# A gather ring of 60 edge tiles that steps address by registers, in a four-stage graph network

## The chip, the cores and the metric

One core of one Trainium2 chip runs the whole kernel in one launch. The metric is the device time of an execution in microseconds. A run of it is profiled as well; all rows below come from that one execution. The engines are called PE (TensorE, the matrix engine), DVE (VectorE), ACT (ScalarE), POOL (GpSimd) and SP (SyncE, which here only issues transfers). PE's clock has two levels, 1.2 and 2.4 GHz; a granted clock of 1.00 in a row is the upper.

## The reference, cut to what matters

A graph of 3125 nodes with 128 features each and 50000 edges, sorted by destination, goes through four stages in turn. `x = layernorm(x + stage(x))` closes each one.

```python
def L0(h, src, dst, e_w):                        # three such layers
    agg = segment_sum(e_w[:, None] * h[src], dst)
    out = agg / clip(segment_sum(e_w, dst), 1.0) @ w_neigh.T + h @ w_root.T + b_root
    return layernorm(relu(out)) 
def L1(x):
    ef = (relu(edge_attr @ We1 + be1) @ We2 + be2) * sigmoid(ts @ Wt + bt)
    msg = relu(concatenate([x[row], ef], 1) @ Wn1 + bn1) @ Wn2 + bn2
    return segment_sum(msg, col) + x
def L2(x):                                       # two such layers, 8 relations
    return segment_sum(einsum('ni,rio->nro', x, W)[src, etypes], dst) + x @ Wl + b
def L3(x):                                       # two such layers, 32 edge types, 8 heads
    a = einsum('ehd,ehd->eh', kT[src, :, etype], q[dst]) * pri / sqrt(16)
    hag = segment_sum(vT[src, :, etype] * edge_softmax(a, dst), dst)
    return layernorm(silu(typed_linear(hag, Wa)) * alpha + x * (1 - alpha))
```

What the change touches is common to all four: rows `x[src]` of a table in memory are fetched for every edge, and the edges' values are summed into their destination node.

## The kernel before

**Tiles, steps and quads.** The sorted edges form 391 tiles of 128. The nodes form 25 blocks of 128. A tile whose edges end in two node blocks is visited once for each, so the kernel walks over steps, not tiles: 391 + 24 visits, padded to STEPS = 416. Sixteen steps are a trip (26 trips), four are a quad (104 quads). A trip is the body of a loop on each engine but POOL, whose stream is written out.

**The eight gather passes.** In each pass POOL's `gathers` issues one indirect DMA a step (L364): 128 rows of the table, chosen by `idx_s[:, j]`, into slot `j % 16` of `G`, which has 16 slots. From the 17th step on, before each quad, it waits until the quad that used the slots before is done (semaphore `quad_done`). DVE's `onehots` builds for each step a 128x128 matrix that says which edge goes to which node of the block (L344; L348 with the edge weight in it). There are 8 such slots, two quads; quad n waits until quad n-2 is done. PE multiplies the one-hot by the gathered rows and sums into the node block in PSUM, whose column comes from a register, loaded 16 at a time (L373). Its lines are L554 (sum of weights) and L555. Its last matmul of a quad raises `quad_done`.

The passes, with names that the texts below use:

- the weight pass: layer 1 of L0, which also sums the weights (129 to 740 us)
- two edge passes: layers 2 and 3 of L0. Beside the aggregation, class `EdgeShare` works off half of L1's edge network each, two tiles a quad: PE L665 into half a PSUM bank, ACT L686 (relu), PE L646, DVE L718 (the mix with the time weight), PE L652 into the same half bank, ACT L697, and SP stores the result to `edge_part`
- the join pass: L1. SP loads one `edge_part` tile a step (the row number is loaded into a register first, L819), DVE adds it to the gathered rows (L836), ACT applies relu (L848), PE L864 and L866 sum
- two relation passes: the two layers of L2, on a table of 8 rows a node
- two score passes: L3, once a layer, on a table of 32 rows of 256 columns a node. PE transposes the one-hots (L1370), ACT copies them out of PSUM (L1359), PE multiplies them by the queries (L1381), DVE multiplies by the gathered keys (L1330) and reduces to one number a head (L1336). SP stores the second half of each gathered row, the values, to memory (L1314), one transfer a quad

Each score pass is followed, after the softmax, by a message phase, which has no gather: SP loads the values back (L1572), DVE builds the one-hots (L344) and weighs the values (L1581, into 8 slots), PE sums (L1598).

## Time and profile before

| | us |
|---|---|
| median of 3 runs | 7395.79 (7387.76 to 7396.11) |
| the profiled execution | 7397.54 |
| its span | 7395.8 |
| weight pass, 129 to 740 | 611 |
| edge passes, 808 to 1447 and 1518 to 2157 | 639 each |
| join pass, 2276 to 2923 | 647 |
| relation passes, 3010 to 3608 and 3666 to 4264 | 598 each |
| score passes, 4757 to 5390 and 6259 to 6891 | 633 and 632 |
| message phases, 5495 to 5668 and 6995 to 7170 | 173 and 175 |

A gather window runs from the pass's first gather to PE's end. What is not listed (tables, weights, the softmax between score and message, setup) makes up the rest of the span. An engine's idle time is put down to what released it: a line of another engine, a transfer, "issue" (nothing that the trace shows) or "remote" (an update of a semaphore that the trace pins to no instruction just before it). Busy times are of one engine; several are busy at once.

### The profile page before, as it was taken

To read this page: it belongs to the slowest core of one execution; us is meant where nothing else is said; L and a number is where in the kernel's file an instruction comes from. 1 tells how busy PE (TensorE), PEld (TensorE's weight loads), DVE (VectorE), ACT (ScalarE), POOL (GpSimd) and SP (SyncE) were. 2 spreads that over 40 slices of the span, in tenths; PEclk is the share of its full clock that TensorE was granted. 3 is DMA by queue.
4 is the path that set the end of the run, shared out by engine and by line. 5 is a ranking of instruction groups with operands and counts; after the bars stand their busy time and mean duration, and the time that the engine had idled before them with its cause. 6 is when DMAs were issued, how large, how long until landed. Compare 5 with 4: busy or idle time off the path is not lost. (4 is left out here: it accounts for less than half of the span.)

```text
span 7395.8 us, 67498 instructions
## 1 busy us (share of the span) xinstructions
PE 3789.5 (51%) x15969; PEld 2833.1 (38%) x15970; DVE 2292.9 (31%) x3665; ACT 841.5 (11%) x1350; POOL 3364.1 (45%) x3550
## 2 busy tenths in 40 slices
PE   3666577767765665644643334534335245334352
PEld 2565455545544555333333311233324122333242
DVE  5222222222232223111111143333275234333753
ACT  0000122222210111000100002200000023000001
POOL 2666466456634664466466611166601211666111
PEclk8555666666665555655655557666668577666685
DMA  1111234334322332311311127844424269444241
GB/s 41 45 45 44 67 97 99 80 81 98 98 65 68 86 86 69 104 46 46 105 47 46 47 90 303 337 131 131 132 64 129 79 267 375 130 131 132 61 137 41
DMA packets 605303, 791.23 MB, mean 107 GB/s; under 512 B 87515, under 2 KB 507345, under 8 KB 592409
## 3 DMA queue, kind: packets, MB, share of 16 engines
q1 hardware_dynamic: 477400, 497.64, 20.3%
q0 software_dynamic: 127808, 292.52, 15.0%
q8 instruction: 37, 0.61, 0.0%
q14 instruction: 58, 0.47, 0.0%
HBM read 433.80 MB, written 356.02 MB: 107 GB/s over the span
## 5 line engine op out<-in xcount | busy, mean ns | idle before, releaser
L364 POOL DMA_INDIRECT G<-table,idx_s x3328 | 3161.2, 950 | 2874.8 <-issue 910.7
L555 PE MATMUL ps<-G,onehot 128*128 128x128 f32 x4160 | 1192.1, 427 | 678.9 <-DVE onehot L344 487.8
L555 PEld LDWEIGHTS ps<-G,onehot 128*128 128x128 f32 x4160 | 920.0, 300 | 895.2 <-issue 894.2
L344 DVE TENSOR_TENSOR onehot<-ps,dl_s 128x512 f32<-128x512 f32 x312 | 212.4, 689 | 1109.3 <-remote 739.2
L1381 PE MATMUL ps<-arena 128*128 x1664 | 346.3, 374 | 333.3 <-ACT arena L1359 219.2
L1381 PEld LDWEIGHTS ps<-arena 128*128 128x128 f32 x1664 | 307.3, 276 | 374.6 <-issue 374.3
L1370 PE MATMUL ps<-ident,onehot 128*128 128x128 f32 x832 | 198.3, 384 | 435.9 <-issue 254.6
L1330 DVE TENSOR_TENSOR arena<-G,ps 128x512 f32<-128x512 f32 x208 | 142.6, 686 | 865.3 <-remote 687.1
L718 DVE SCALAR_TENSOR_TENSOR arena<-ps,vecs,arena 128x256 f32<-128x256 f32 x208 | 100.6, 483 | 950.7 <-ACT arena L697 517.0
L864 PEld LDWEIGHTS ps<-ones,onehot 128*128 128x128 f32 x832 | 222.1, 327 | 277.1 <-issue 277.1
L866 PE MATMUL ps<-onehot,arena 128*128 128x128 f32 x832 | 321.7, 490 | 0.0
L1370 PEld LDWEIGHTS ps<-ident,onehot 128*128 128x128 f32 x832 | 140.7, 199 | 468.4 <-issue 428.3
L864 PE MATMUL ps<-ones,onehot 128*128 128x1 f32 x832 | 192.8, 301 | 247.4 <-ACT arena L848 143.9
L344 DVE TENSOR_TENSOR onehot<-iota_row,dl_s 128x512 f32<-128x512 f32 x416 | 284.9, 685 | 107.0 <-PE ps L1598 79.9
L1106 POOL DMA_INDIRECT sorted_x<-Hn,pos_i x50 | 48.0, 960 | 591.4 <-POOLq L1631 576.8
L554 PEld LDWEIGHTS ps<-ones,onehot 128*128 128x128 f32 x832 | 222.9, 327 | 245.6 <-issue 244.9
L1287 DVE COPY arena<-ps 128x1024 f32<-128x1024 f32 x200 | 235.7, 1219 | 250.1 <-DMA table<-arena 230.7
L554 PE MATMUL ps<-ones,onehot 128*128 128x1 f32 x832 | 184.2, 291 | 231.6 <-DVE onehot L348 217.2
L652 PE MATMUL ps<-arena 128*128 128x128 f32 x832 | 221.6, 412 | 148.0 <-issue 103.7
L646 PE MATMUL ps<-arena 128*128 128x256 f32 x416 | 211.7, 605 | 162.4 <-ACT arena L686 114.0
L348 DVE TENSOR_SCALAR onehot<-ps,dl_s,w_s 128x128 f32<-128x128 f32 x416 | 138.9, 402 | 467.2 <-remote 359.5
L1598 PE MATMUL ps<-arena,onehot 128*128 128x128 f32 x1664 | 226.2, 284 | 109.4 <-DVE arena L1581 82.7
(287 smaller groups left out, 4601.7 us busy)
## 6 DMA issues: line engine op xcount, KB each, us to landing
table<-arena SPq DMA_DIRECT2D x100, 2048.0 KB
G<-table,idx_s POOLq DMA_INDIRECT x3328
values<-G SPq DMA_DIRECT2D x208, 256.0 KB
arena<-values SPq DMA_DIRECT2D x208, 256.0 KB
arena<-edge_times SPq DMA_DIRECT2D x208, 128.0 KB
edge_part<-arena SPq DMA_DIRECT2D x208, 128.0 KB
arena<-edge_part SPq DMA_DIRECT2D x416, 64.0 KB
table<-arena SPq DMA_DIRECT2D x50, 512.0 KB
```

Of the source, the lines that this page charges most:

```text
L344: is_dst = dve.tensor_tensor(onehot[:, 4 * (q % 2):4 * (q % 2) + 4, :], iota.unsqueeze(1).to_broadcast([P, 4, P]), dl_s[:, ds(j, 4)].unsqu ...
L364: pool.indirect_dma_start(G[:, j % U, 0:width], None, tab, bass.IndirectOffsetOnAxis(ap=idx_s[:, j:j + 1], axis=0)).then_inc(gathered[j % ...
L554: pe.matmul(accf[:, ds(totals[u], 1)], o, ones[:, 0:1], start=False, stop=False, skip_group_check=True)
L555: mm = pe.matmul(accf[:, ds(b, P)], o, G[:, u, 0:H], start=False, stop=False, skip_group_check=True)
L646: pe.matmul(self.half_b, self.We2, self.hid[:, r, :], start=True, stop=True, skip_group_check=True).then_inc(turned.sem, 1)
L652: mm = pe.matmul(self.half_a[:, c * P:(c + 1) * P], self.ef[:, r, c * P:(c + 1) * P], self.Wn1b, start=True, stop=True, skip_group_check=True)
L864: pe.matmul(accf[:, ds(totals[u], 1)], o, ones[:, 0:1], start=False, stop=False, skip_group_check=True)
L866: mm = pe.matmul(accf[:, ds(b, P)], relu_h[:, u % HALF, :], o, start=False, stop=False, skip_group_check=True)
L1287: dve.tensor_copy(rows32[:, m % 3, :, kv * H + 64:(kv + 1) * H].rearrange("p t (g c) -> p g t c", g=2), ps[:, 4 * kv + 2:4 * kv + 4, :].re ...
L1370: mm = pe.transpose(ps[:, q, c * P:(c + 1) * P], onehot[:, 4 * (q % 2) + c, :], ident[:, :])
L1381: mm = pe.matmul(ps[:, 4 + q, c * P:(c + 1) * P], onehotT[:, q % 2, c * P:(c + 1) * P], Qn_flat[:, ds(b, P)], start=True, stop=True)
L1598: mm = pe.matmul(accf[:, ds(b, P)], o, msgs[:, 4 * (q % 2) + c, :], start=False, stop=False, skip_group_check=True)
```

## The change

Rows are gathered once for each edge tile, 391 a pass, into `ring`, 60 tiles at the end of the arena. Tile t goes to slot `t % 60`. POOL waits, from tile 60 on and once in four tiles, for the step that is at most the last to use the tile's predecessor (24 steps of straddling are allowed for). One group of four tiles after its issue POOL waits for a group's transfers and raises `arrived`. A step no longer knows its slot: two small tables, made at setup, hold each step's column in the ring (`slot_i`) and the number of groups that a quad needs (`need_i`). PE, and DVE and SP where they read the ring, load these into registers (`step_slots`, `step_need`). One-hots, `relu_h` and `msgs` get 16 slots, four quads; the edge network's mix follows two quads behind instead of one.

```diff
+EDGE_TILES = -(-E // P)
+TILE_QUADS = -(-EDGE_TILES // 4)
+RING = 60
...
-        onehot = sb("onehot", [P, HALF, P])
+        onehot = sb("onehot", [P, U, P])
...
-                    if not (first and q < 2):
-                        dve.wait_ge(quad_done.sem, quad_done.at(n - 1))
+                    if not first:
+                        dve.wait_ge(quad_done.sem, quad_done.at(n - 3))
...
-            for j in range(STEPS):
-                n = j // 4
-                if j % 4 == 0 and j >= U:
...
-                pool.indirect_dma_start(G[:, j % U, 0:width], None, tab,
-                                        bass.IndirectOffsetOnAxis(ap=idx_s[:, j:j + 1], axis=0)).then_inc(gathered[j % U].sem, 16)
+        def gathers(pool, tab, width, freed, joins=None):
+
+            def hand_over(k):
+
+                pool.wait_ge(gathered[k % U].sem, gathered[k % U].at(64 * (k // U) + 16 * min(4, EDGE_TILES - 4 * k)))
+                if joins is not None:
+                    joins(pool, k)
+                pool.sem_inc(arrived.sem, 1)
+            for t in range(EDGE_TILES):
+                if t % 4 == 0 and t >= RING:
+                    freed(pool, (t - RING + 3 + NB - 1) // 4)
+                pool.indirect_dma_start(ring[:, ds(t % RING * 2 * H, width)], None, tab,
+                                        bass.IndirectOffsetOnAxis(ap=idx_s[:, t:t + 1], axis=0)).then_inc(gathered[t // 4 % U].sem, 16)
+                if t % 4 == 3 and t >= 7:
+                    hand_over(t // 4 - 1)
+            for k in range((EDGE_TILES - 4) // 4, TILE_QUADS):
+                hand_over(k)
...
+        def step_slots(eng, regs, j):
+
+            eng.load(regs, slot_i[0:1, ds(j, len(regs))])
+            return [eng.snap(r, min_val=0, max_val=(RING - 1) * 2 * H) for r in regs]
+
+        def step_need(eng, n):
+
+            return eng.value_load(need_i[0:1, ds(n, 1)], min_val=1, max_val=TILE_QUADS)
...
                         blocks = step_blocks(pe, i * U)
+                        slots = step_slots(pe, slot_cols, i * U)
...
+                                pe.wait_ge(arrived.sem, step_need(pe, i * QUADS + u // 4) + arrived.base)
                                 pe.wait_ge(onehot_ready.sem, onehot_ready.at(i * QUADS + u // 4 + 1))
...
-                            pe.wait_ge(gathered[u].sem, gathered[u].at(16 * (i + 1)))
-                            o, b = onehot[:, u % HALF, :], blocks[u]
+                            o, b = onehot[:, u, :], blocks[u]
...
-                            mm = pe.matmul(accf[:, ds(b, P)], o, G[:, u, 0:H],
+                            mm = pe.matmul(accf[:, ds(b, P)], o, ring[:, ds(slots[u], H)],
...
-                if not (first and q < 1):
-                    self.mix(nc.vector, i * QUADS + q - 1, (q + 1) % 2, not (first and q < 3))
+                if not (first and q < 2):
+                    self.mix(nc.vector, i * QUADS + q - 2, q % 2, not first)
```

In the join pass SP no longer loads a row number a step. It loads four tiles of `edge_part` at a time into the second half of the ring's slots, POOL's hand-over waits for them too, and DVE adds in place, one step at a time and two quads behind. In the score pass the multiply and the store go by steps, and the transposed one-hots pass through two PSUM banks instead of four.

```diff
+                    for k in range(TILE_QUADS):
+                        if 4 * k >= RING:
+                            sp.wait_ge(mixed.sem, mixed.at((4 * k - RING + 3 + NB - 1) // 4 + 1))
+                        if k >= HALF:
+                            sp.wait_ge(arrived.sem, arrived.at(k - HALF + 1))
+                        sp.dma_start(pairs[:, 4 * k % RING:4 * k % RING + 4, H:2 * H],
+                                     edge_part[4 * k:4 * k + 4, :, :].rearrange("t e f -> e t f")).then_inc(ring_in[k % HALF].sem, 16)
...
-                        dve.tensor_tensor(hidden[:, r:r + 4, :], share[:, r:r + 4, :], G[:, 4 * q:4 * q + 4, 0:H], ALU.add).then_inc(mixed.sem, 1)
+                        for c in range(4):
+                            sum_ = dve.tensor_tensor(hidden[:, r + c, :], ring[:, ds(slots[c], H)], ring[:, ds(slots[c] + H, H)], ALU.add)
...
+                                slots = step_slots(sp, sp_cols, n * 4)
+                                sp.wait_ge(arrived.sem, step_need(sp, n) + arrived.base)
+                                for c in range(4):
+                                    sp.dma_start(values[ds(n * 4 + c, 1), :, :].rearrange("a e f -> (a e) f"),
+                                                 ring[:, ds(slots[c] + H, H)]).then_inc(ring_out[q].sem, 16)
...
-                            if not fresh:
-                                pe.wait_ge(evac.sem, evac.at(n - 3))
+                            if not (fresh and q < 2):
+                                pe.wait_ge(evac.sem, evac.at(n - 1))
```

At setup three of the five fields that PE lays out by step are laid out by tile, since gathers now go by tile, and DVE makes the two tables.

**Order on POOL, in the weight pass.** Before: the first 16 gathers and then four for each wait.

```order
L364 DMA G<-table,idx_s 128x128 x16
L364 DMA G<-table,idx_s 128x128 [waits quad_done]
L364 DMA G<-table,idx_s 128x128 x3
L364 DMA G<-table,idx_s 128x128 [waits quad_done]
L364 DMA G<-table,idx_s 128x128 x3
L364 DMA G<-table,idx_s 128x128 [waits quad_done]
```

Now, from the fourteenth group on; `gatheredK` is the transfer semaphore of an earlier group.

```order
L387 DMA arena<-table,idx_s 128x128 [waits gathered11]
L387 DMA arena<-table,idx_s 128x128 x3
L387 DMA arena<-table,idx_s 128x128 [waits gathered12]
L387 DMA arena<-table,idx_s 128x128 x3
L387 DMA arena<-table,idx_s 128x128 [waits gathered13,quad_done]
L387 DMA arena<-table,idx_s 128x128 x3
L387 DMA arena<-table,idx_s 128x128 [waits gathered14,quad_done]
```

The waits for `quad_done` begin at the 61st gather instead of the 17th; between the groups there is the wait for an earlier group's transfers, ahead of its hand-over.

**Order on PE, in an edge pass, one quad in the loop's peeled first trip.** Before (`arena` is the edge network's data):

```order
L646 MATMUL ps<-arena 128x256 [waits evac,copied]
L665 MATMUL ps<-arena 128x256 [waits ring_in2]
L555 ISA [waits gathered8,onehot_ready]
L555 MATMUL ps<-G,onehot 128x128
L555 ISA [waits gathered9]
L555 MATMUL ps<-G,onehot 128x128
L652 MATMUL ps<-arena 128x128 [waits copied]
L652 MATMUL ps<-arena 128x128
L555 ISA [waits gathered10]
L555 MATMUL ps<-G,onehot 128x128
L555 ISA [waits gathered11]
L555 MATMUL ps<-G,onehot 128x128
```

Now:

```order
L691 MATMUL ps<-arena 128x256 [waits evac,copied]
L710 MATMUL ps<-arena 128x256 [waits ring_in2]
L415 TENSOR_LOAD need_i
L415 ISA x2
L593 REGISTER_ALU
L600 ISA [waits onehot_ready,arrived]
L600 MATMUL ps<-arena,onehot 128x128
L600 ISA
L600 MATMUL ps<-arena,onehot 128x128
L697 MATMUL ps<-arena 128x128 [waits copied]
L697 MATMUL ps<-arena 128x128
L600 ISA
```

The four waits for single transfers are gone. A load of `need_i` and a wait for `arrived` stand between the edge network's matmuls and the quad's first aggregation.

**Order on DVE, in the loop of a score pass, one quad.** Before:

```order
L342 REGISTER_ALU
L344 ISA [waits quad_done]
L344 TENSOR_TENSOR onehot<-iota_row,dl_s 128x512
L1327 REGISTER_ALU [waits gathered14,gathered15,gathered13,gathered12]
L1329 REGISTER_ALU [waits made]
L1330 TENSOR_TENSOR arena<-G,ps 128x512 [waits copied]
L1335 REGISTER_ALU
L1336 ISA [waits mixed]
L1336 TENSOR_REDUCE arena<-arena 128x32
```

Now, from the one-hot to the second of the four products (two more products and the reduction follow as before):

```order
L365 TENSOR_TENSOR onehot<-ps,dl_s 128x512
L410 ISA
L410 TENSOR_LOAD slot_i
L411 ISA
L415 TENSOR_LOAD need_i
L415 ISA x2
L1386 REGISTER_ALU
L1387 REGISTER_ALU [waits arrived]
L1389 REGISTER_ALU [waits made]
L1391 ISA [waits copied]
L1391 TENSOR_TENSOR arena<-arena,ps 128x128
```

Two loads stand ahead of the waits, and the one multiply over 512 columns is four over 128, with a register instruction ahead of each.

## Rows read from the trace of the kernel before

**Rows 1.** The page: busy time of the engines, and a costly group.

```profile
PE 3789.5 (51%) x15969; PEld 2833.1 (38%) x15970; DVE 2292.9 (31%) x3665; ACT 841.5 (11%) x1350; POOL 3364.1 (45%) x3550
...
L348 DVE TENSOR_SCALAR onehot<-ps,dl_s,w_s 128x128 f32<-128x128 f32 x416 | 138.9, 402 | 467.2 <-remote 359.5
```

**Rows 2.** One line in full, L364: durations in ns, then its waits.

```profile
L364 POOL DMA_INDIRECT G<-table,idx_s x3328: 938/945/1452, 129.7 to 6879.0; - x196
...
  issue: 910.7, 2948
...
  remote: 375.5, 143
  DVE arena L1330: 216.0, 91
  PE ps L555: 188.6, 111
  PE ps L866: 51.5, 26
```

**Rows 3.** Table by stage: busy time and instructions of each engine per stretch.

```profile
core 0: us, PE busy (x) PEld busy (x) DVE busy (x) ACT busy (x) POOL busy (x), PEclk, DMA share, GB/s
129.00:740.00 611.00, 378.68 (x1680) 359.60 (x1680) 139.54 (x419) 0.00 (x0) 392.80 (x416) 0.51 0.18 45
808.00:1447.00 639.00, 481.87 (x1670) 326.33 (x1669) 159.94 (x520) 140.48 (x311) 394.09 (x416) 0.65 0.39 96
...
2276.00:2923.00 647.00, 399.01 (x1680) 365.23 (x1680) 138.98 (x211) 65.78 (x105) 397.67 (x416) 0.51 0.32 84
3010.00:3608.00 598.00, 261.21 (x896) 197.09 (x896) 70.77 (x105) 0.56 (x1) 392.67 (x416) 0.54 0.18 46
...
4757.00:5390.00 633.00, 257.65 (x1249) 222.72 (x1249) 197.85 (x313) 62.96 (x105) 398.68 (x416) 0.63 0.46 129
...
5495.00:5668.00 173.00, 113.97 (x836) 99.07 (x834) 129.23 (x206) 1.56 (x1) 1.05 (x2) 1.00 0.53 152
```

**Rows 4.** Order of time: start, length, instruction, idle before; weight, then relation pass.

```profile
175.66 0.94 POOL L364 DMA_INDIRECT G<-table,idx_s  x1 [2.71 <-remote]
...
187.15 0.77 PE L555 MATMUL ps<-G,onehot 128*128 128x128 f32 x2
...
192.96 1.36 DVE L348 TENSOR_SCALAR onehot<-ps,dl_s,w_s 128x128 f32<-128x128 f32 x4 [10.61 <-remote]
193.07 0.94 POOL L364 DMA_INDIRECT G<-table,idx_s  x1 [2.73 <-remote]
...
3137.55 0.94 POOL L364 DMA_INDIRECT G<-table,idx_s  x1 [4.52 <-remote]
```

**Rows 5.** One line in full, L373: PE's register loads, ns min/median/max.

```profile
L373 PEldq TENSOR_LOAD <-blk_i x416: 330/925/1295, 129.0 to 7157.0; - x139
```

**Rows 6.** Waits in the first edge pass: total, times, longest.

```profile
ACT arena L697 <- PE ps L665: 136.1, 60, 4.2
...
ACT arena L686 <- remote: 98.4, 24, 5.7
...
PE ps L646 <- ACT arena L686: 61.1, 27, 4.8
...
PEld ps L652 <- DVE arena L718: 25.4, 25, 6.0
```

**Rows 7.** Order of time: ScalarE at the start of the first edge pass.

```profile
827.74 0.47 ACT L697 ACTIVATE arena<-ps,vecs 128x256 f32<-128x256 f32 x1 [9.72 <-remote]
```

**Rows 8.** Waits in the join pass.

```profile
DVE arena L836 <- DMA arena<-edge_part: 339.0, 75, 8.5
```

**Rows 9.** One line in full, L1314: SP's stores of values, issue in ns.

```profile
L1314 SPq DMA_DIRECT2D values<-G x208: 3/372/1405, 4764.5 to 6883.3; - x104
```

**Rows 10.** Groups by line, VectorE in the first score pass.

```profile
L1330 DVE TENSOR_TENSOR arena<-G,ps 128x512 f32<-128x512 f32 x104 | 71.3, 686 | 434.0 <-remote 373.7 <-issue 36.5 <-DMA G<-table,idx_s 12.2
```

**Rows 11.** Waits in the first message phase.

```profile
DVE onehot L344 <- PE ps L1598: 39.8, 51, 1.8
```

More of the change, by code:

```diff
@@ L811, in _, with freed, joins @@
                 def _(pool):
-                    gathers(pool, table, H)
+                    def freed(pool, n):
+                        pool.wait_ge(mixed.sem, mixed.at(n + 1))
+                    def joins(pool, k):
+                        pool.wait_ge(ring_in[k % HALF].sem, ring_in[k % HALF].at(16 * (k // HALF + 1)))
+                    gathers(pool, table, H, freed, joins)
                 @block.sync
                 def _(sp):
-                    def body(i, first):
-                        for u in range(U):
-                            j = i * U + u
-                            t = nc.values_load(tile_i[0:1, ds(j, 1)], engines=(sp.engine,), min_val=0, max_val=TILES - 1,
-                                               skip_runtime_bounds_check_because="a tile number by construction")
-                            if u % 4 == 0 and not (first and u < HALF):
-                                sp.wait_ge(mixed.sem, mixed.at(i * QUADS + u // 4 - 1))
-                            sp.dma_start(share[:, u % HALF, :], edge_part[ds(t, 1), :, :].rearrange("a e f -> (a e) f")).then_inc(ring_in[u % HALF].sem, 16)
-                    trips(sp, body)
+                    pairs = ring.rearrange("p (r c) -> p r c", c=2 * H)
+                    for k in range(TILE_QUADS):
+                        if 4 * k >= RING:
[4 more added lines that the diff above has]
+                                     edge_part[4 * k:4 * k + 4, :, :].rearrange("t e f -> e t f")).then_inc(ring_in[k % HALF].sem, 16)
                 @block.vector
@@ L845, in body @@
                             act.wait_ge(mixed.sem, mixed.at(n + 1))
-                            if not (first and q < 2):
-                                act.wait_ge(quad_done.sem, quad_done.at(n - 1))
-                            act.activation(relu_h[:, r:r + 4, :], hidden[:, r:r + 4, :], ACT.Relu).then_inc(evac.sem, 1)
+                            if not first:
+                                act.wait_ge(quad_done.sem, quad_done.at(n - 3))
+                            act.activation(relu_h[:, 4 * q:4 * q + 4, :], hidden[:, r:r + 4, :], ACT.Relu).then_inc(evac.sem, 1)
                     trips(act, body)
```

180 lines of the change are left out of this document (101 added, 79 removed).

## The prediction

> **What bounds the kernel now.** The page comes first: no engine is busy much over half the span, and POOL, whose work in the passes is the gathers alone, stands at 45% [rows 1]. So I went to the one line that all eight passes share, L364, and asked what it waits for. One gather is 0.945 us, and 2948 of the 3328 follow the one before after an idle time put down to "issue", 910.7 / 2948 = 0.309 us: a gather every 1.25 us is POOL's own pace. Beyond that it stands still behind four releasers, 375.5 + 216.0 + 188.6 + 51.5 = 831.6 us [rows 2]. Third comes the table by stage [rows 3]: six rows stand for ten, since the second edge, relation, score and message windows are within 2 us of the first (639, 598, 632 and 175 us). The eight gather windows are 611 + 2x639 + 647 + 2x598 + 633 + 632 = 4997 us; POOL is busy 393 to 399 us in each, and with 416 gaps of 0.309 us that is some 522 us. No pass is at POOL's pace, none at PE's busy time, so they are bound by the round trip between the two.
>
> What that trip is shows in order of time [rows 4]. In the weight pass PE's last matmuls of the quads that it had one-hots for begin at 187.15 and end at 187.92 us. VectorE, which waits for nothing but that quad's semaphore, starts at 192.96 us, POOL at 193.07. The release comes 5 us after the last matmul, is called "remote", and comes to both at once. The stall before it was 17.41 us earlier (175.66), with 12 gathers in between: 12 x 1.254 + 2.73 - 0.31 = 17.5 us. So three quads (12 steps) go through for each late release. In a relation pass 24 gathers go by before a stall of 4.52 us. While POOL issues gathers, PE's semaphores reach the others late and in lots; I treat the cause as unknown and the cadence as given. The ring of 16 tiles and the two quads of one-hots are then too short to bridge a lot.
>
> **The change, part by part, against the profiled execution** (7397.54 us; its span is 1.74 us less, the median of the runs shown 1.75 us less).
>
> Gathers. 391 for 416: 25 x 1.254 = 31 us a pass of POOL's pace. Without stalls a pass is 391 x 1.254 = 490 us. To that I add 15 us for the last tile's way through hand-over, one late release and PE: 505 us is the floor of a pass. The hand-over itself waits for a group whose successor has already been issued; it costs POOL its own instruction only, which I put at 0 (between 0 and one issue gap, 98 x 0.309 = 30 us a pass). A step sees its tile one group, 5 us, later, but 33 tiles or more are in stock.
>
> The lots. Four quads of one-hots instead of two let PE work through four quads for each late release, or 5 where it takes 3 now: 17.4 / 4 = 4.35 us a quad, below POOL's 490 / 104 = 4.71. That just covers the lateness, and the 33 tiles (41 us) of lead cover POOL. So the weight pass and both relation passes should run at POOL's pace: 505 us each for 611 and 598, together 106 + 2 x 93 = 292 us. PE has room: 379 us busy in the weight pass, 261 in a relation pass [rows 3]. PE's added loads: one of 16 registers per trip at 0.93 us (the median of such a load, 0.33 the least) and four of one register at most 0.33 us each [rows 5], 26 x 2.25 = 59 us of sequencer time per pass; 379 + 59 is still under 490.
>
> Edge passes. Here the trip is another one. Its edge work goes PE, ScalarE, PE, ScalarE through one half bank, and ScalarE waits for PE (136.1 us, and 98.4 us "remote") and PE for ScalarE (61.1) [rows 6]. The change touches none of that, only VectorE's mix, now two quads behind (25.4 us of PE's weight loads waited for it). With PE 482 us busy of 639 at a mean granted clock of 0.65, between its two levels [rows 3], the pass can't be left to POOL. Against a gain of 25 us and of what POOL's stalls cost PE stand 59 us of register loads in PE's queue, which here are partly in the open. And at the start of the pass POOL now runs 60 gathers on end, 75 us, not 16: in the first 20 us of the pass now, ScalarE waits 9.72 us for one late release [rows 7], so the start gets worse, while at the end POOL is done early and releases are prompt. I take 635 us each, no change but for 4 us (2 x 4 = 8). Ends: 505, and 639 + 59 = 698.
>
> Join pass. VectorE's add waits 339.0 us in 75 pieces for the edge_part transfer [rows 8], which SP issues step by step behind a register load. Those become 98 loads of four tiles, up to eight ahead. The add becomes four of 128 columns and lags by two quads. What is late next is POOL; PE is busy 399 us, with relu_h in four quads. 530 us for 647, 117 us. Ends: 505 and 647.
>
> Score passes. SP's 104 stores become 416 of a quarter of the size, 4 x 0.372 = 1.5 us a quad [rows 9] of SP's time, beside two loads of 0.33, out of a quad of 4.7 us: hidden, unless the ring must wait for them. VectorE's multiply waits 373.7 us "remote" and takes 686 ns [rows 10]; four of 128x128, at 402 ns by the nearest operation of that size, one-hot L348 [rows 1], are 1.61 us, so 0.92 us more a quad. By the Trainium skill (Perfetto Trace Analysis, section Optimizing Scalar/DVE Operations) a PSUM operand costs VectorE about 125 ns an instruction, and larger operations are better only where the engine is full; three more would then be 0.38 us a quad, an estimate, and the trace has the engine at 198 of 633 us, not full. With the 0.92 us, two loads and the 198 us that the pass shows [rows 3] VectorE comes to some 198 + 96 + 69 = 363 us, under 490. The turn into PSUM may now be two quads ahead, not four; the transposed one-hots were two before, so two in flight was the limit already. Between full (505) and unchanged (633) I take 555, as VectorE's longer turn sits in the stretch when releases are prompt: 78 + 77 = 155 us.
>
> Message phases. VectorE's one-hot waits 39.8 us for PE in 173 [rows 11]; with four quads of slots that goes, and VectorE itself (129 us) and its gaps remain: 25 us each of the 40, 50 in all. Ends 0 and 80. Setup: nine small VectorE operations more, fewer matmuls: 0 (some 5 us either way).
>
> Sum: 292 + 8 + 117 + 155 + 50 = 622 us. 7397.5 - 622 = 6775; less 1.75 for the median, 6775 within rounding: I forecast 6775 us.
>
> **The rivals.** *Every pass at the floor.* Gather windows 8 x 505 = 4040, 957 us less, and 50: 6390 us. For it: POOL's stalls are the only thing that all passes share. Against: the edge passes' half bank.
>
> *The stalls stay.* Late releases are as late as POOL's run is long, and a longer ring only makes longer runs, with the same stall per gather. Then the gain is 8 x 31 = 250 us and 781 of the 832 us remain: 50 + 50 more, 7047 us. For it: the relation pass has runs of 24 gathers with longer stalls (4.52 us for 24) than the weight pass (2.7 for 12) [rows 4]. Against: 0.19 us a gather is less than 0.23, and two quads of slots were the limit in both.
>
> *Slower.* POOL's pauses are what lets releases through. With a ring of 60 it hardly pauses, and where only two quads are in flight, in the score passes, each lot moves two quads: 52 x 17.4 = 905 us instead of 633, +545 for two; the edge passes come to 698, +118. With the other gains (292 + 117 + 50) the time is 7397 + 545 + 118 - 459 = 7601 us. It decides from 2.9 quads a lot (17.4 / 6.08) downward. Against: once PE falls behind by 33 tiles POOL has to pause again, which brings today's pace back. By the Trainium skill (Perfetto Trace Analysis, section Matmul Optimizations) all eight PSUM banks should be in use; the turn gives up two of its four, and by that rule the score passes are where this rival would show. No row here has the turn waiting for a bank.
>
> *It does little.* If the edge, score and join passes are all bound by their own trips, only 292 us and the messages come: 7055 us, which falls in with the second rival.
>
> **How the numbers follow.** Forecast (6500 to 6950) 0.60; every pass at the floor, below 6500, 0.17; stalls stay or little done, 6950 to 7380, 0.18; slower 0.04; no change 0.01. The range that leaves out 2 in 10 reaches from the floor rival, 6420, to the stalls rival, 7080. About 0.2% (15 us) is what a measurement here can tell from none: faster 0.94, within it 0.02, slower 0.04.
>
> **What would show it.** Gathers 3128 and POOL's waits on PE near zero in the weight and relation windows, each 500 to 520 us: right. A stall of some 2 to 5 us every four to six quads there: the stalls rival. Edge windows near 635 with ScalarE's waits for PE unchanged; a window of 505 or of 700 makes that step wrong. The edge_part wait gone from VectorE. Score windows of 905 with ScalarE waiting for the turn: the slower one. The forecast fails if the lots grow with POOL's run, since four quads of slots cover 17.4 us and little more.

## The result, and the profile after

The changed kernel takes 7688.92 us (median of 8 runs, 7679.36 to 7695.51) against 7390.75 us before: a ratio of 1.0401, 95% interval 1.0390 to 1.0413. It is 4.0% slower; 6775 us was forecast.

The page of the changed kernel: POOL does 200 gathers less and still stands idle, and VectorE's one-hots wait "remote" no less than before (916.7 us here, 739.2 us at L344 of the kernel before).

```profile
span 7677.5 us, 74871 instructions
...
PE 3726.4 (49%) x15969; PEld 2833.3 (37%) x15970; DVE 2364.6 (31%) x4616; ACT 841.7 (11%) x1350; POOL 3156.6 (41%) x3350
...
L365 DVE TENSOR_TENSOR onehot<-ps,dl_s 128x512 f32<-128x512 f32 x520 | 351.5, 685 | 1473.1 <-remote 916.7
```

The table by stage answers [rows 3]; the score window here goes to the end of SP's stores. Columns as there.

```profile
133.00:760.00 627.00, 387.21 (x1680) 369.98 (x1678) 139.44 (x416) 0.00 (x0) 368.96 (x391) 0.51 0.16 41
828.00:1540.00 712.00, 485.96 (x1678) 328.80 (x1676) 159.65 (x517) 141.10 (x313) 369.17 (x391) 0.64 0.33 84
...
2434.00:3141.00 707.00, 386.80 (x1680) 363.56 (x1680) 165.44 (x523) 66.03 (x106) 369.30 (x391) 0.50 0.26 73
3227.00:3819.00 592.00, 214.58 (x896) 181.44 (x896) 69.64 (x105) 0.00 (x0) 368.87 (x391) 0.58 0.17 43
...
4964.00:5672.00 708.00, 286.19 (x1248) 238.98 (x1248) 220.13 (x625) 62.09 (x104) 369.49 (x391) 0.58 0.40 111
...
5776.00:5907.00 131.00, 105.34 (x846) 97.50 (x846) 125.93 (x210) 0.00 (x0) 0.00 (x0) 1.00 0.71 208
```

The weight pass is 16 us longer (627 for 611), an edge pass 73, the join pass 60, a relation pass 4 to 6 shorter. A score pass, 628 us to VectorE's last reduction before, is 708. A message phase is 43 us shorter, from the end of its first quad to the end of its last (167 us before, 124 now).

Where the time sits inside a pass is seen when it is cut at the end of its 16th and its 88th quad. The first edge pass, before and then after:

```profile
808.30:920.90 112.60, 75.12 (x260) 49.44 (x258) 24.87 (x81) 22.15 (x47) 71.84 (x76) 0.67 0.37 91
920.90:1350.70 429.80, 332.82 (x1152) 226.54 (x1152) 111.08 (x360) 96.44 (x215) 270.88 (x286) 0.65 0.40 98
1350.70:1446.10 95.40, 72.96 (x257) 49.97 (x257) 23.49 (x77) 21.89 (x49) 51.32 (x55) 0.66 0.37 92
```

```profile
827.70:986.00 158.30, 74.47 (x260) 48.98 (x258) 25.64 (x85) 21.74 (x46) 90.06 (x96) 0.63 0.28 72
986.00:1456.20 470.20, 348.65 (x1152) 237.70 (x1152) 111.40 (x360) 97.11 (x217) 272.80 (x289) 0.61 0.36 91
1456.20:1536.20 80.00, 60.98 (x256) 40.78 (x256) 22.43 (x72) 21.49 (x48) 6.61 (x7) 0.82 0.26 69
```

Start 46 us worse, middle 40 worse (5.97 to 6.53 us a quad), end 15 better. Read POOL's count too: in the middle it issues 289 gathers for 72 quads, four a quad as before. Its wait counts steps and allows for the worst straddle. Every straddled tile adds a step, so in the course of a pass its lead grows from 33 tiles to 57, and the 25 gathers saved only let it finish early. Cut the same way by the quads' last matmuls (in a score pass those that turn the one-hots), the eight passes together give: starts +275 us (23 to 49 each), middles +132 (edge 40 and 30, join 46, the others at most 7), ends -135. From PE's last turn in a score pass to the end of the first message quad it is 47 and 53 us longer, the message phases take 43 us less each. 275 + 132 - 135 + 100 - 86 = 286; the spans differ by 281.7.

The start, in order of time, from the weight pass:

```profile
147.83 0.77 PE L600 MATMUL ps<-arena,onehot 128*128 x2
...
151.88 0.77 PE L600 MATMUL ps<-arena,onehot 128*128 x2
...
172.06 0.16 PE L599 MATMUL ps<-ones,onehot 128*128 128x1 f32 x1 [3.32 <-issue]
174.16 0.37 PE L600 MATMUL ps<-arena,onehot 128*128 x1 [1.94 <-issue]
176.96 0.37 PE L600 MATMUL ps<-arena,onehot 128*128 x1 [2.43 <-issue]
179.75 0.16 PE L599 MATMUL ps<-ones,onehot 128*128 128x1 f32 x1 [2.42 <-issue]
...
198.80 1.37 DVE L369 TENSOR_SCALAR onehot<-ps,dl_s,w_s 128x128 f32<-128x128 f32 x4 [42.75 <-remote]
...
226.77 0.94 POOL L387 DMA_INDIRECT arena<-table,idx_s  x1 [18.82 <-PE ps L600]
```

POOL runs 60 gathers on end from 133 to 208 us. After some 20 us of that PE issues one matmul piece every 2 to 3.5 us, with nothing to wait for ("issue") and one-hots and rows at hand. VectorE waits 42.75 us for one release: that of the second quad, whose last matmul had ended at 148.60 us. The releases of the first four quads reach VectorE 12, 50, 61 and 17 us after their last matmuls' ends. So [rows 4] was right that PE's releases come late, but the lateness is no fixed 5 us, and that is not all: PE's instructions themselves are held up.

The end of the first score pass:

```profile
5612.12 58.20 SPq L1374 DMA_DIRECT2D values<-arena  x63
...
5624.96 1.27 DVE L1397 TENSOR_REDUCE arena<-arena 128x32 f32<-128x512 f32 x2
...
5672.01 1.28 ACT L1599 ACT_TABLE_LOAD   x1 [55.87 <-PEq L1352]
5672.05 3.62 DVE L1529 TENSOR_TENSOR arena<-arena,w_s 128x3328 f32<-128x3328 f32 x1 [45.82 <-PEq L1352]
```

VectorE is done at 5626; SP still has most of these 63 stores to issue, and the phase can't end before it. Before, VectorE went on 0.32 us after its last reduction.

### The profile page after: what moved, and what is told of

Its sections match the earlier page's. It is cut to its first block and busy times, and to the rows that moved or that the text cites. A ratio compares the mean times of both kernels' runs of the same rounds, so it can differ in the third digit from the quotient of the medians.

```text
span 7677.5 us, 74871 instructions
## 1 busy us (share of the span) xinstructions
PE 3726.4 (49%) x15969; PEld 2833.3 (37%) x15970; DVE 2364.6 (31%) x4616; ACT 841.7 (11%) x1350; POOL 3156.6 (41%) x3350
## 3 DMA queue, kind: packets, MB, share of 16 engines
q0 software_dynamic: 120608, 276.12, 13.8%
## 5 line engine op out<-in xcount | busy, mean ns | idle before, releaser
L387 POOL DMA_INDIRECT arena<-table,idx_s x3128 | 2953.8, 944 | 3345.2 <-issue 897.4
L600 PE MATMUL ps<-arena,onehot 128*128 x4160 | 1107.4, 411 | 832.5 <-issue 469.0
L600 PEld LDWEIGHTS ps<-arena,onehot 128*128 128x128 f32 x4160 | 891.8, 295 | 996.7 <-issue 995.5
L365 DVE TENSOR_TENSOR onehot<-ps,dl_s 128x512 f32<-128x512 f32 x520 | 351.5, 685 | 1473.1 <-remote 916.7
L1391 DVE TENSOR_TENSOR arena<-arena,ps 128x128 f32<-128x128 f32 x832 | 185.3, 282 | 839.2 <-POOLq L383 305.0
L1442 PE MATMUL ps<-arena 128*128 x1664 | 390.4, 409 | 45.5 <-issue 35.9
L1442 PEld LDWEIGHTS ps<-arena 128*128 128x128 f32 x1664 | 338.0, 301 | 87.2 <-issue 87.0
L697 PEld LDWEIGHTS ps<-arena 128*128 128x128 f32 x832 | 166.5, 281 | 273.9 <-issue 206.6
L1420 ACT ACTIVATE arena<-ps 128x512 f32<-128x512 f32 x208 | 124.2, 597 | 1207.6 <-remote 446.8
```

The source lines that it names most:

```text
L365: is_dst = dve.tensor_tensor(onehot[:, 4 * q:4 * q + 4, :], iota.unsqueeze(1).to_broadcast([P, 4, P]), dl_s[:, ds(j, 4)].unsqueeze(2).to_b ...
L387: pool.indirect_dma_start(ring[:, ds(t % RING * 2 * H, width)], None, tab, bass.IndirectOffsetOnAxis(ap=idx_s[:, t:t + 1], axis=0)).then_i ...
L600: mm = pe.matmul(accf[:, ds(b, P)], o, ring[:, ds(slots[u], H)], start=False, stop=False, skip_group_check=True)
L697: mm = pe.matmul(self.half_a[:, c * P:(c + 1) * P], self.ef[:, r, c * P:(c + 1) * P], self.Wn1b, start=True, stop=True, skip_group_check=True)
L1391: product = dve.tensor_tensor(prod[:, q % 2, c, :], ring[:, ds(slots[c], H)], ps[:, 4 + q, c * P:(c + 1) * P], ALU.mult)
L1442: mm = pe.matmul(ps[:, 4 + q, c * P:(c + 1) * P], onehotT[:, q % 2, c * P:(c + 1) * P], Qn_flat[:, ds(b, P)], start=True, stop=True)
```

## The experiments

Theory S: while POOL issues gathers, the other engines' instruction streams are served slowly, the more so the longer POOL has run without a stop, and its pauses let them through. Theory I: the added instructions cost their own time. Runs made together share a chip. The kernel before took 7402.6 us beside the runs without gathers, with the lead of 16, without loads of `need_i` and with the long pause; 7341.2 us beside the quarter of the rows, the loads alone, the gains together and the first run with 64 columns; 7386.9 us beside the 16 slots, the mix, one column and the pause in the kernel before; 7395.1 us beside the rest. Every run is one execution but two (192 columns, and the second run with 64), which are four each. Pass times run from the first gather to PE's last aggregation or query.

**No gathers.**

```diff
-                pool.indirect_dma_start(ring[:, ds(t % RING * 2 * H, width)], None, tab, ...
+            pool.memset(ring.rearrange("p (r c) -> p r c", c=2 * H)[:, :, 0:width], 0.0)   # once a pass
```

> The changed kernel with the gathers left out: POOL clears the ring once a pass (8 to 16 us) and raises its hand-overs without fetching, so the sums are of zeros. Theory S (while POOL issues gathers, the other engines' instruction streams and PE's semaphores are served slowly): the passes come to the pace that the end of the edge pass shows after POOL's last gather, three quads at 3.75 us and one at 8.6, 19.9 us a trip: 26 x 19.9 = 517 us and 8 for the edge passes (709 now), about 420 for the weight pass (627), 450 for the join pass (705), 320 for a relation pass (592), and SP's 3.64 us a quad, 380 and 16, for a score pass (707); in all some 5800 us. Theory I (the added register loads and waits cost their time whoever works beside them): the edge and join passes stay within 40 us of 709 and 705, the whole at 7000 us or more.

5555.22 us. The table by stage (weight, edge, join, relation, score):

```profile
132.00:554.00 422.00, 364.62 (x1679) 353.28 (x1677) 140.80 (x414) 0.00 (x0) 5.04 (x1) 0.52 0.00 0
624.00:1153.00 529.00, 404.63 (x1667) 271.48 (x1665) 161.44 (x519) 140.36 (x311) 3.38 (x1) 0.82 0.24 64
1879.00:2291.00 412.00, 379.96 (x1678) 361.49 (x1676) 163.04 (x518) 65.60 (x105) 3.64 (x1) 0.51 0.21 61
2389.00:2653.00 264.00, 161.32 (x876) 152.97 (x875) 69.12 (x100) 0.32 (x1) 0.00 (x0) 0.76 0.00 0
3460.00:3850.00 390.00, 228.42 (x1264) 181.81 (x1256) 219.02 (x628) 64.13 (x107) 12.90 (x1) 0.78 0.27 83
```

The kernel leaves out the gathers and POOL's waits for them; every added load and every wait for `arrived` is in place. The passes take 422, 529, 412, 264 and 390 us, those of theory S within 60; the whole, for which it had 5800, is 245 us less. PE's releases now land 0.01 us after the last matmul's end, for all 104 quads of the weight pass. So the instructions are cheap by themselves; the gathers make the time. In the weight and relation passes a part of that is POOL's own pace, some 490 us by the prediction's reckoning; an edge pass falls from 712 to 529 us, and both are above it.

**A quarter of the rows.**

```diff
-                pool.indirect_dma_start(ring[:, ds(t % RING * 2 * H, width)], None, tab,
+                pool.indirect_dma_start(ring[0:32, ds(t % RING * 2 * H, width)], None, tab,
```

> The changed kernel with each gather fetching 32 of its 128 rows; the other rows of the ring are zeros, cleared once a pass (8 to 16 us). The count of POOL's gathers stays 391 a pass. Theory S1 (it is the rows, their descriptors and packets, that hold the others up): the passes come to within 10% of those without gathers, 520 us for an edge pass, 254 to 330 for a relation pass unless POOL's own pace is then the bound, 490 us or whatever a short gather takes; starts of 35 to 75 us; in all 5600 to 6300 us. Theory S2 (it is POOL's instruction alone, whatever it moves): as the changed kernel, 7650 to 7700 us, starts of 116 to 161 us.

7722.0 us, an edge pass 706, starts of 112 to 160 us. A gather takes

```profile
L391 POOL DMA_INDIRECT arena<-table,idx_s x3128 | 2725.7, 871 | 2199.5 <-issue 867.6 <-PE ps L604 388.6 <-DMA values<-arena 320.4
```

0.871 us instead of 0.944. S1 falls as far as data goes: POOL's queue moved 83.94 MB instead of 276.12, and the others were held up as before. It did so in nearly as many packets (108096 for 120608), so that a cost per packet, rather than POOL's instruction, is not ruled out.

**The lead of 16 tiles.**

```diff
-                if t % 4 == 0 and t >= RING:
-                    freed(pool, (t - RING + 3 + NB - 1) // 4)
+                if t % 4 == 0 and t >= 16:
+                    freed(pool, (t - 16) // 4)
```

> The changed kernel with one bound altered: POOL may be 16 tiles ahead of the finished steps from the 17th gather on, as in the kernel before, though the ring holds 60. Theory S: the run of 60 gathers on end at each pass's start goes; the first 16 quads, 116 to 161 us now, come back to 90 to 113 us, 276 us over eight passes; the ends, which the longer lead had shortened by 135 us, give up to 60 us back: 7400 to 7470 us. Theory I: the starts stay as they are, within 10 us each, 7680 us.

7521.36 us. Starts of 91 to 128 us (115 to 161 in the changed kernel): the run of 60 gathers is the cause of the starts. The first edge pass's start, 158.30 us in the changed kernel and 112.60 before:

```profile
800.00:915.50 115.50, 79.80 (x260) 53.37 (x258) 25.65 (x86) 22.11 (x47) 71.84 (x76) 0.63 0.34 89
```

The middles of the edge and join passes stay at 6.50 to 6.73 us. The whole is 51 us above theory S's range. The score middles rose from 6.04 and 6.09 to 6.54 and 6.49, 65 us in the two passes, which the expectation had not: these passes take 705 and 703 us until VectorE goes on, where they took 707 and 710.

**No loads of `need_i`.**

```diff
-                                pe.wait_ge(arrived.sem, step_need(pe, i * QUADS + u // 4) + arrived.base)
+                                pe.wait_ge(arrived.sem, arrived.at(i * QUADS + u // 4 + 1))
```

> The changed kernel without the loads of need_i: a quad waits for as many groups as there are quads so far, a constant of the loop, and POOL raises six hand-overs more at the end. Five or six instructions a quad go from PE, SP and VectorE. Theory S: what goes is worth more than its own time, since streams are served slowly under the gathers: the middle quads of the edge and join passes from 6.5 and 6.7 to 6.2 us (30 us a pass), SP's lateness at the end of a score pass from 45 to 25 us; the starts stay at 116 to 161 us: 7530 us. Theory I: the middle quads come down by the loads' own 0.6 us only where PE is the one waited for, to the 6.0 and 6.1 of the kernel before, 130 us, and the score pass by 5: 7540 us, and the starts come down in the same proportion, by 5 us each.

7555.52 us, as both said. The edge middles barely moved (6.44 and 6.51), the join's came to 6.47 from 6.72, the relation passes to 580 and 583 us from 591 and 594, which neither theory had. Over half of the gain is in the score passes, as theory S had it: SP ends 25 and 21 us after VectorE's last reduction, for 44, and it goes on after 680 and 670 us for 707 and 710.

**A long pause.**

```diff
                 if t % 4 == 3:
+                    for r in range(2):
+                        pool.memset(pad[:, :], 0.0).then_inc(padded.sem, 1)      # 128 x 512
+                        padded.base += 1
+                        pool.wait_ge(padded.sem, padded.base)
```

> The changed kernel with a pause: after each four gathers POOL clears a scratch tile twice, each time waiting for it, about 1.2 us. Theory S: each pause lets the other engines through, no run is longer than four gathers; the pass goes by POOL's pace of 98 x 6.2 = 608 us and some 15, the starts fall to 100 us, edge and join passes from 705 to 640, the weight pass to 610, the relation pass to 610, a score pass to 640: 7300 to 7400 us. Theory I: POOL's 118 us a pass come on top wherever POOL is waited for, and nothing else alters: 7700 to 8200 us.

7642.05 us, in neither theory's range. A group takes 6.65 us, so the pause is 1.7 us, not 1.2, and all eight passes go at that pace: middles of 6.32 to 6.40 us a quad, starts of 95 (score) to 119. With POOL held back 1.7 us in every group an edge pass is faster (664 us) than without (709), and the join pass as well (670 for 705); the weight pass (662 for 627) and the relation passes (657 for 591 and 594) pay for it.

**One part alone: 16 slots in the kernel before.**

```diff
-                    if not (first and q < 2):
-                        dve.wait_ge(quad_done.sem, quad_done.at(n - 1))
+                    if not first:
+                        dve.wait_ge(quad_done.sem, quad_done.at(n - 3))
```

> The kernel before with one part of the change alone: 16 one-hot slots and 16 slots of weighed values, the one-hot waiting for the quad four before instead of two, and the edge network's mix two quads behind; gathers and ring as before. Theory R (under the gathers PE's semaphores pass at a limited rate, so depth does not help): the six passes without a change in lag within 10 us each, and only the message phases, which have no gathers, come down, by 43 us each as in the changed kernel: 7300 us where the kernel before takes 7390. If the lag of the mix is what slows the edge passes' middle (6.0 to 6.5 us a quad), that shows here: 6.4 to 6.5, and the whole is then 7370 to 7380. Theory F (a fixed lateness of 17 us, as the prediction had it): the weight and relation passes fall by 50 us or more each, 7150 us.

7294.27 us, 1.3% under the kernel before beside it. The weight pass is 607 us, the relation passes 593 and 592, the edge middles 6.04 and 6.10; the message phases 123 and 125 for 167. Twice the depth does nothing under the gathers and 43 us without them. Theory F, the prediction's, falls; POOL's ring is still 16 tiles here, but with both longer, in the changed kernel, the weight and relation middles are 5.83 and 5.70 us a quad for 5.75 and 5.69.

**The mix back to one quad behind.**

```diff
-                if not (first and q < 2):
-                    self.mix(nc.vector, i * QUADS + q - 2, q % 2, not first)
+                if not (first and q < 1):
+                    self.mix(nc.vector, i * QUADS + q - 1, (q + 1) % 2, not (first and q < 3))
```

> The changed kernel with the edge network's mix put back to one quad behind, all else as changed. If the lag slows the edge passes: their middle quads come from 6.5 to 6.0 us, 35 us a pass, 7620 us. If it is the ring's addressing and hand-over, the middle stays at 6.4 to 6.6 and the whole within 15 us of 7689.

7678.52 us, edge middles 6.49 and 6.39. The lag isn't it.

**Loads alone, hand-over alone, addressing alone, in the kernel before.** Three kernels, the loads of registers, POOL's hand-over, and the ring's slot from a register (with its load once a trip):

```diff
+                        pe.load(more_cols, sum_i[0:1, ds(i * U, U)])                      # loads: a trip
+                                pe.value_load(sum_i[0:1, ds(i * QUADS + u // 4, 1)], ...) # and a quad
...
+                if hand and j % 4 == 3 and j >= 7:                                        # hand-over
+                    hand_over(n - 1)
...
-                            mm = pe.matmul(accf[:, ds(b, P)], o, G[:, u, 0:H],
+                            mm = pe.matmul(accf[:, ds(b, P)], o, G...[:, ds(slots[u], H)],   # addressing
```

> The kernel before with the register loads of the change added on PE and nothing else: 16 registers a trip and one a quad in the five passes of the two layer types that aggregate straight from the ring; the loaded values aren't used. Theory S: instructions of PE are served slowly under the gathers: the middle quads of the two edge passes go from 6.0 to 6.4 us, 30 to 45 us a pass, the relation passes, where PE waits anyway, stay within 10 us: 7460 to 7500 us. Theory L (only POOL's longer runs cost): within 20 us of the kernel before.

> The kernel before with the hand-over alone, in the five passes of layers that aggregate straight from the ring: POOL waits for the transfers of the group before the last issued and raises a semaphore, and PE waits for that once a quad instead of for each transfer. If the hand-over is what slows the edge passes, their middle quads go from 6.0 to 6.4 us or more, 30 us a pass, 7450 us. If not, 6.0 to 6.1 and the whole within 30 us of the kernel before, as a step sees its data one group later and the ring of 16 has room for three groups only.

> The kernel before with the ring's slot taken from a register in each aggregating matmul, loaded 16 at a time from a table of the same slots as before. If the addressing is what slows the edge passes, their middle goes from 6.0 to 6.4 us or more, 7450 us. If not, within 20 us of the kernel before, as with the loads alone.

7345.43 us beside 7341.2, as theory L had it and not S; 7416.05 and 7463.09 beside 7395.1. The edge middles are 6.01 and 6.00 with the loads, 6.04 and 6.12 with the hand-over, 6.42 and 6.46 with the addressing. In one and the same stretch of the first edge pass, the kernel before, that with the loads, and that with the addressing:

```profile
920.00:1350.00 430.00, 333.07 (x1153) 226.69 (x1153) 110.38 (x358) 96.82 (x216) 270.18 (x286) 0.65 0.40 98
```

```profile
920.00:1350.00 430.00, 335.55 (x1148) 229.15 (x1148) 111.13 (x360) 96.39 (x215) 272.39 (x287) 0.65 0.37 99
```

```profile
920.00:1350.00 430.00, 311.34 (x1075) 212.19 (x1076) 102.84 (x335) 89.99 (x201) 253.72 (x269) 0.65 0.39 92
```

1153, 1148 and 1075 matmul records in 430 us: the addressing costs 6 to 7%, the loads nothing, and the granted clock is the same in all. So a matmul whose moving operand is found by a register is what makes the edge passes' middle slow, 32 and 30 us here where the change cost 40 and 30; why it is dear there and free in the weight and relation passes (609.7 and 596 us) is not settled. The join pass has such operands on VectorE only; that they make its middle slow is argued, not shown.

**The gains together.** Lead 16, no need loads, and ScalarE issuing two of a quad's four stores:

```diff
-                                for c in range(4):
+                                for c in range(2):
                                     sp.dma_start(values[ds(n * 4 + c, 1), :, :]...
+                                slots = step_slots(act, act_cols, n * 4 + 2)
+                                act.wait_ge(arrived.sem, arrived.at(n + 1))
+                                for c in range(2):
+                                    act.dma_start(values[ds(n * 4 + 2 + c, 1), :, :]...
```

> The changed kernel with POOL's lead bound to 16 tiles, without the loads of need_i, and with the four value stores of a quad issued two by SP and two by ScalarE, each loading its own two slots. Theory S: the three gains add, as each takes another part: 160 us by the lead and 130 by the loads as measured, and the 45 us that SP was late at the end of each score pass: 7689 - 160 - 130 - 90 = 7310 us, faster than the kernel before. Theory I': SP was late because the pass was, and ScalarE's new instructions hold up the copies of the one-hots: the score passes stay at 640 us or more and the whole at 7390 to 7450 us.

7250.86 us beside 7341.2. The score pass goes straight on:

```profile
5332.32 1.27 DVE L1400 TENSOR_REDUCE arena<-arena 128x32 f32<-128x512 f32 x2
5333.92 3.63 DVE L1539 TENSOR_TENSOR arena<-arena,w_s 128x3328 f32<-128x3328 f32 x1 [0.33 <-PEq L1355]
```

0.33 us where SP had kept VectorE waiting 45.82: SP's stores were the score passes' end. The three gains add: 7310 us was forecast with the kernel before at 7391 (98.9%), and 98.8% of the kernel beside it was measured.

**Short pauses.** The combined kernel with one clearing of 64, 1 or 192 columns (and the wait for it) after each four gathers, and the kernel before with 64.

```diff
                 if t % 4 == 3:
+                    pool.memset(pad[:, :], 0.0).then_inc(padded.sem, 1)
+                    padded.base += 1
+                    pool.wait_ge(padded.sem, padded.base)
```

> The run before this (lead of 16, no need loads, stores split) with a short pause after each four gathers: one clearing of 64 columns and the wait for it, about 0.6 us where the longer pause was 1.7 us by the pace of 6.7 us a group. Theory S with a threshold (a pause lets the others through, however short): every pass at POOL's pace of 5.6 us a group, 98 x 5.6 + 20 = 570 us, an edge pass as well: 6900 to 7000 us. Theory S with a capacity (each gather takes a share of what serves the others, so that only the mean rate counts): the relation passes, 1.40 us a gather already, stay at 550 to 570; edge and join passes stay at 660: 7300 us, within 40 us of the run without pause.

> The combined run with the pause made shorter still: one column cleared instead of 64, about 0.05 us less by the 0.12 and 0.20 us that clearings of 8 and 128 columns take at setup. Theory of a threshold: what counts is that POOL stops, each pass 5 us shorter, 40 us in all, 7095 us on the same chip. Theory of a capacity: what the pause loses comes back as stalls, within 15 us of the combined run with 64 columns (7134, or 2.8% below the kernel before).

> The kernel before with the short pause after each four gathers (clearing 64 columns and waiting for it, 0.75 us by the pace of 5.74 us a group in the combined run) and nothing else. Theory P (regular pauses do by themselves what the stalls did irregularly, so that the ring is not needed): the edge and join passes come down by 20 to 40 us, the weight and relation passes to POOL's pace of 104 x 5.74 = 597 and some 10, which is where they are: 7270 to 7330 us. Theory Q (the pause adds to the stalls that POOL has anyway, as its ring of 16 is too short): 104 x 0.75 = 78 us a pass in the passes that POOL bounds, 7500 us or more.

> The combined run with a pause of 192 cleared columns instead of 64, by the clearings at setup some 0.1 us more. Theory of a threshold near 0.7 us: edge passes already at their best with 64 columns, each pass gets 10 us longer by 98 x 0.1: 60 to 80 us more than with 64 columns. Theory that the gain grows with the pause until POOL's pace is the bound: edge passes from 630 to POOL's 98 x 5.8 + 25 = 595 us, join pass 590, weight and relation passes 5 to 10 us longer: 30 to 60 us less than with 64 columns.

> The combined run with the pause of 64 columns again, timed against the kernel before: 2.8% faster as in the single look, an interval within 0.3%, if that look was typical; between 1.0 and 2.8% if 0.05 us of pause can tip the edge passes, as the run with one column suggests.

With 64 columns 7134.43 us beside 7341.2 in the first run, 7244.06 beside 7395.1 in the second: ratio 0.9790 (0.9774 to 0.9807). With one column 7270.56 beside 7386.9. With 192 columns 7209.21: ratio 0.9750 (0.9733 to 0.9766), 2.5% under the kernel before and the fastest of those with an interval. In the kernel before the pause loses, 7476.44 beside 7386.9. Theory Q had the loss, but not its place: the edge passes grow by 30 and 20 us, the weight pass by 10, the others by 3 to 6, and none by 78; why is not shown. POOL in an edge pass with 192 columns:

```profile
1102.54 0.94 POOL L389 DMA_INDIRECT arena<-table,idx_s  x1 [0.30 <-issue]
1103.47 0.28 POOL L392 MEMSET pad<- 128x192 f32 x1
1104.58 0.95 POOL L389 DMA_INDIRECT arena<-table,idx_s  x1 [0.83 <-issue]
```

A group takes 5.80 us (5.69 with 64 columns, 5.64 with one). The edge passes take 641 and 647 us with 192 columns, 657 and 661 with 64, 651 and 671 with one, 657 and 661 without a pause. The two runs with 64 columns differ in them (627 and 634 in the first), and none is near the 570 or 595 us of the theories, so neither a threshold nor a steady gain is shown. The relation pass stays at 566 to 581 us with a pause or without: a gather takes some 1.43 us there, 1.25 of its own and the rest as pause or as stall.

## Why the prediction was wrong

**What bounds the kernel: half right.** The round trip beside the gathers bounds it; without them every pass is 26 to 55% shorter than in the changed kernel. But the reading of the trip failed, and with it the sum. [Rows 4] shows releases 5 us late, and I took the lateness as a fixed delay that comes in lots of 17.4 us, "the cadence as given". In the first run of gathers the releases came 12 to 61 us late.

**The lots: the step that failed.** "Four quads of one-hots instead of two let PE work through four quads for each late release" has depth cover a delay. What the gathers take is a rate: in a run without a stop PE gets a piece of a matmul every 2 to 3.5 us, and the third and fourth quads of the first edge pass take 41.6 and 32.5 us. Depth can't cover a rate. The prediction's own sign of failing, lots that grow with POOL's run, is what came. 16 slots alone in the kernel before gave 0 in the weight and relation passes, for which the sum had 292 us. In the changed kernel, where the ring is longer too, these passes measured +16, and -6 and -4.

**Gathers: failed.** 31 us a pass were to come off POOL's pace. POOL's allowance is counted in steps, so it still issues four gathers a quad through the middle, and the saved ones show at the end alone: 135 us over eight passes, against 275 that the starts lost.

**Edge passes: forecast 635 us, measured 712.** That the start gets worse was seen and put at next to nothing; it cost 46 and 49 us. The 59 us of register loads cost nothing by themselves (the run with loads alone); the addressing, which I gave no price, cost 32 and 30 alone, where the middles lost 40 and 30. That the mix's lag is worth little held.

**Join pass: forecast 530, measured 707.** The wait for edge_part [rows 8] did go; no row of it is left. What is late next is not POOL but VectorE's add, itself held up:

```profile
ACT arena L903 <- DVE arena L888: 529.9, 86, 12.2
...
DVE onehot L365 <- remote: 322.9, 29, 40.9
...
POOL arena L387 <- DVE arena L888: 167.6, 28, 19.9
```

**Score passes: forecast 555, measured 708.** "Hidden, unless the ring must wait for them" is the step: the stores were not hidden, the ring waited 163.3 us for them, and so did the phase at its end. The price was a median, though [rows 9] had 1405 ns as its longest, and it left out the register instructions that go with each store. One store is 0.339 us at the median and up to 1.387 us; four with their loads take SP 3.6 us a quad even without gathers (374 us for 104 quads in that run), where the sum had 1.5 and two loads of 0.33. Two lines of the changed kernel, the stores and VectorE's products (least, median and most ns of one, and when):

```profile
L1374 SPq DMA_DIRECT2D values<-arena x832: 3/339/1387, 4972.3 to 7208.5; - x167
...
L1391 DVE TENSOR_TENSOR arena<-arena,ps x832: 277/280/290, 4972.3 to 7163.8; 128x128 f32<-128x128 f32 x167
```

The ring's wait for the stores (sum in us, count, longest):

```profile
POOL arena L387 <- DMA values<-arena: 163.3, 37, 20.6
```

VectorE's four products take 0.88 us a quad where 1.61 was reckoned from L348, 0.19 us more than the one of [rows 10]. By the Trainium skill (Perfetto Trace Analysis, section Optimizing Scalar/DVE Operations) three more instructions on PSUM would be 0.38 us, by the prediction's estimate; the trace has half of that, 0.19 us, and in neither case did it decide. By the rule on PSUM banks (the Trainium skill, Perfetto Trace Analysis, section Matmul Optimizations) the turn with two banks would have been the place; in the first score pass of the changed kernel it waits for VectorE's one-hots, and for ScalarE's copies, which free the banks, not at all (6.6 us once in the second):

```profile
PE ps L1431 <- DVE onehot L365: 253.0, 63, 15.9
```

**Message phases: right, and mis-sized:** 25 us each forecast, 43 measured; VectorE had no gaps left to keep.

**The rivals.** The slower one had the mechanism, "POOL's pauses are what lets releases through", at a chance of 0.04, with the wrong place and price: not the score passes' two quads in flight (905 us each; 708) but the first 60 gathers of all eight passes, SP, and the addressing. The argument against it, that POOL must pause once PE is 33 tiles behind, holds for the middles: the relation and score middles did not move. The starts come before it. The stalls rival had the middles right (in a relation pass mostly 20 to 24 gathers for a stall of 3.9 to 4.6 us, 24 for 4.5 before) and missed the starts.

## What to carry to other kernels

Before a queue is made longer, find out whether it bridges a delay or feeds a rate: take the producer away in one run and see what the consumer does alone. A producer that may run further ahead first runs further on end, so look at the start of each pass, not at its mean. And price an instruction that is added to an idle engine by the rows from the stretch in which it will run, the maximum and not the median.

## What the runs showed of the hardware

While POOL issues gathers, the other engines' instructions are held up, the more so the longer POOL has gone on, and PE's releases come late. In the first score pass of the changed kernel the time is counted from the first gather after POOL had stood idle for more than 1 us. Of SP's instructions that began within 2 us of it, 13 of 423 took 0.66 us or more; at 8 to 10 us it was 41 of 72, at 12 to 14 us 11 of 15, and with POOL stopped 48 of 1003. Of these held-up instructions in all, 292 of 299 took 0.67 to 0.73 us and seven 1.39 to 1.42; PE's matmul pieces in the weight pass's run of 60 gathers begin 2.1, 2.8 or 3.5 us apart. These are steps of 0.7 us, for which no run shows the reason. In the score pass's run of 60 gathers SP began one instruction every 1 to 2 us. The hold-up does not depend on how many rows a gather moves (32 or 128). What is shared is not shown; no run took POOL's gathers away and left it equally busy with something else.
